# A decoder with 64-best cross attention: the order of work around the selection, the values in four parts, and the drive of a recurrence

## The chip, the cores and the metric

The kernel runs on one core of one Trainium2 chip. The metric is the device time of one execution in microseconds; the time before is the median of three runs. Beside it stands one execution taken by the hardware profiler.

## The reference, cut to what matters

The program is a decoder of four layers on `x` (4 x 512 x 256) with a context `ctx_1024` (4 x 1601 x 256). Each layer has self-attention, cross attention and a feed-forward part. Two places are changed.

The first is the cross attention of layer 1: 16 heads of width 16, low-rank projections of rank 128, and a softmax over the 64 best of 1601 scores of each query:

```
q, k, v = (inp @ U) @ V + b                    # rank 128, then 16 heads of 16
scores  = q @ k.T * 16 ** -0.5                 # 512 x 1601 for a batch and head
vals, idx = top_k(scores, 64)
attn = zeros.at[rows, idx].set(softmax(vals))  # 0 for all other keys
out  = (attn @ v) merged over heads, then another low-rank product
```

The second is a small recurrence inside the attention part of layer 0. It makes eight steps, with `ctx`, the attention's output, the same in all of them:

```
u  = tanh(ctx @ w_ctx + xs @ w_x + b_inl)
vs = vs + 0.1 * (u - xs - vs)
xs = xs + 0.1 * vs
```

## The kernel before, in words

TensorE multiplies, ScalarE evaluates functions and copies out of PSUM, VectorE and GpSimd do elementwise work, SP issues most DMAs. Each stage writes one program for each engine; the order on an engine is the order in which its program is written, and semaphores join them.

**The 64-best stage** (`best_keys_stage`, from L796) goes over 256 tiles: 4 batches x 16 heads x 4 tiles of 128 queries. For one tile, number n, the steps are these:

- TensorE writes the scores, 128 x 1601, into four PSUM banks (L1073).
- VectorE takes the eight greatest of each of 17 segments (MAX8, L1232), then the greatest of these candidates (`first`). From the greatest of all it makes `negmax` (L1224), upon which ScalarE evaluates the exponentials of the tile, straight from PSUM (L1194). The scores' banks are free after that. On the candidates VectorE goes on with rounds: MATCH_REPLACE8 (L1250) takes away the last eight found and MAX8 finds the next eight, until it has the 56th greatest, the `edge`. The rounds are numbered by k from 1 to 12, and between them stand the segments of tile n+1, from round 5 on.
- ScalarE turns the edge into an exponential (L1169), and evaluates the Sign of all exponentials against it (`count_below`, L1176); their sum, `balance`, tells how many lie above. GpSimd multiplies exponentials by these signs (`below`, L993).
- Two tiles later in its own order VectorE finds the eight greatest of the products (L1263), picks with `wanted` and `balance` the one that is the 64th of the tile (`pick_last`, L1270, with an accumulator), and makes of it the bound (`bound_it`).
- ScalarE evaluates the Sign against that bound (`check`, L1183), and GpSimd multiplies exponentials by it (`keep`, L987): these are the weights, `probs`.
- TensorE turns them in two halves of 8 and 5 blocks (L1086) through two PSUM banks, ScalarE copies each half to `probsT` (`copy_turned`, L1163), and when all four tiles of a head are there, TensorE multiplies them by the values in one block of 52 matmuls of 128 x 32 (L1100), which are 104 rows in the trace. ScalarE copies the output (L1211), TensorE turns it (L1107), and VectorE divides by the sum (`keep_output`).

The order in one iteration n: on TensorE the scores of n, an output's turning, the values of a head, the turns of tile n-4, and then products for later heads and batches; on ScalarE the exponentials of n, `count_below` of n-1, copies of those products, the first turned copy of n-3, `check` of n-2, the second turned copy of n-3, an output copy. On GpSimd `below`, `keep`, and the splitting of projected keys and queries into three bf16 parts (four instructions in a row).

The products for later heads and batches (the dictionary `during`) are: turning the context and x, low-rank products (`low_k`, `low_v`, `low_q`), keys and queries (`k`, `q`) which GpSimd splits and SP stores to DRAM, and values (`v`). What the first head needs of keys and queries is made ahead of the loop (`beginning`); all other products stand in iterations, sometimes several in one. SP loads keys and queries back for two heads at a time, with twelve DMAs.

**The recurrence** (`recurrence_stage`, L1555 to L1605) has 32 turns, 8 steps x 4 batches. In a turn TensorE first adds `drive` (that is `ctx @ w_ctx + b_inl`) into PSUM by two products with the identity (L1571), then four products with the state (L1576); ScalarE evaluates the tanh from PSUM (L1605), and VectorE makes speed, state and rest (L1588, L1590, L1594), each 128 x 1024.

Of the kernel before, what the change touches and what calls it, by code (L numbers as in the profile page):

```python
# [792 lines left out]
TOP, BEST_SCALE = 64, 0.25  # L793


def best_keys_stage(core, ctx_in, best, up, down, bq, bk, bv, v, bufs):  # L796
# [9 lines left out]
    LAG, EXPS = 3, best.exps.shape[1]  # L806
# [9 lines left out]
    halves = [(0, 8), (8, MT - 8)]  # L816
    CHUNKS = [(c, min(4, MT - c)) for c in range(0, MT, 4)]
    chunk = lambda c: slice(c * BANK, min(M, (c + 1) * BANK))
# [3 lines left out]
    def keys_first(b, fs):  # L822
        out = []
        for c in range(len(CHUNKS)):
            out += [("turn_ctx", b, c, 0), ("turn_ctx", b, c, 1), ("low_k", b, c)] + [("k", b, f, c) for f in fs]
        return out

    def values_after(b):
        out = []
        for c, (t, n) in enumerate(CHUNKS):  # L830
            out += [("low_v", b, c)] + [("v", b, t + i) for i in range(n)]
        return out

    beginning = [("turn_x", 0, 0), ("turn_x", 0, 1), ("low_q", 0), ("q", 0, 0)] + keys_first(0, (0,))
    during = {}

    for c in range(len(CHUNKS)):
        during[c] = [("k", 0, 1, c)]
    for i, name in enumerate(values_after(0)):
        during.setdefault(4 + i // 5, []).append(name)  # L840
    during[TT + LAG + 2] = [("q", 0, 1)]
    for b in range(1, B):
        for i, name in enumerate([("turn_x", b, 0), ("turn_x", b, 1), ("low_q", b), ("q", b, 0), ("q", b, 1)] + keys_first(b, (0, 1)) + values_after(b)):
            during.setdefault(PER * (b - 1) + 12 + i, []).append(name)
    heads_out = {TT * (i + 1) + LAG + 1: i for i in range(B * HB - 1)}
# [3 lines left out]
    order = beginning + [name for n in sorted(during) for name in during[n]]  # L849
# [6 lines left out]
    bank_of = {name: core.bank(i % BANKS if i < FIRST else 7) for i, name in enumerate(order)}  # L856

    last_bank, before_in_bank = None, {}
    for i, name in enumerate(beginning):
        before_in_bank[name] = order[i - BANKS] if i >= BANKS else None  # L860
        if i % BANKS == 7:
            last_bank = name
    for n in range(N + LAG + 3):
        if n - 1 in heads_out:
            before_in_bank["output", heads_out[n - 1]] = last_bank
            last_bank = ("output", heads_out[n - 1])
        for name in during.get(n, []):
            before_in_bank[name] = last_bank
            last_bank = name
    before_in_bank["output", B * HB - 1] = last_bank  # L870

    GROUP = 2
    loads = {}
    for g in range(2, N // (TT * GROUP)):
        loads.setdefault(TT * GROUP * (g - 1), []).append(g)
    stored_before = lambda b, f: [split.at[name] for name in [("k", b, f, c) for c in range(len(CHUNKS))] + [("q", b, f)]]

    with stage(nc, "context_loaded_0", "context_loaded_1", "made_ready", "made_copied", "split_step", "stored_0", "stored_1", "v_stored_0", "v_stored_1",
               "keys_loaded_0", "keys_loaded_1", "scores_ready", "maximum_ready", "edge_ready", "edge_exp_ready", "exp_ready", "below_ready",
               "below_taken", "counted", "probs_ready", "checked", "probs_turned", "turned_copied", "values_ready", "output_copied",  # L880
               "output_turned", "out_kept", "segment_step", "round_step", "last_ready", "bound_ready", "wanted_ready", "dve_step") as (
            block, context_loaded_0, context_loaded_1, made_ready, made_copied, split_step, stored_0, stored_1, v_stored_0, v_stored_1,
            keys_loaded_0, keys_loaded_1, scores_ready, maximum_ready, edge_ready, edge_exp_ready, exp_ready, below_ready,
            below_taken, counted, probs_ready, checked, probs_turned, turned_copied, values_ready, output_copied,
            output_turned, out_kept, segment_step, round_step, last_ready, bound_ready, wanted_ready, dve_step):
        context_loaded, stored, v_stored, keys_loaded = (context_loaded_0, context_loaded_1), (stored_0, stored_1), (v_stored_0, v_stored_1), (keys_loaded_0, keys_loaded_1)

        @block.sync
        def _(sp):
            chunks_loaded = [0]  # L890

            def load_chunk():
                i = chunks_loaded[0]
                if i >= len(CHUNKS) * B:
                    return
                b, c = divmod(i, len(CHUNKS))
                t, n = CHUNKS[c]
                if i >= 2:

                    sp.wait_ge(made_ready, at["turn_ctx", (i - 2) // len(CHUNKS), (i - 2) % len(CHUNKS), 1])  # L900
                if n > 1:
                    sp.dma_start(bufs.rows[:, i % 2, 0:n], ctx_in[b, t * P:(t + n) * P].rearrange("(t p) d -> p t d", p=P)).then_inc(context_loaded[i % 2], 16)
                else:
                    sp.dma_start(bufs.rows[0:M - t * P, i % 2, 0], ctx_in[b, t * P:M]).then_inc(context_loaded[i % 2], 16)
                chunks_loaded[0] += 1

            def store(name):
                s = split.at[name] - 1
                b, f = name[1], name[2]
# [7 lines left out]
            def store_values(b):  # L917
                sp.wait_ge(made_copied, at["v", b, MT - 1])
                sp.dma_start(best.v_kept[b], v[:, b % 2]).then_inc(v_stored[b % 2], 16)

            def load(g):
                b, f = divmod(g, HB // GROUP)
                f = f * GROUP * dh // P
                for place in range(2):
                    last = max((s for s in stored_before(b, f) if (s - 1) % 2 == place), default=0)
                    if last:
                        sp.wait_ge(stored[place], 16 * PARTS * ((last - 1) // 2 + 1))
                if g >= 2:

                    sp.wait_ge(scores_ready, TT * GROUP * (g - 1))  # L930
                h = GROUP * g % HB
                for r, parts in enumerate(stack):
                    rows = slice(r * dh, (r + 1) * dh)
                    sp.dma_start(best.ks[rows, g % 2], best.k_parts[parts[0], :, b, h:h + GROUP]).then_inc(keys_loaded[g % 2], 16)
                    sp.dma_start(best.qs[rows, g % 2], best.q_parts[parts[1], :, b, h:h + GROUP]).then_inc(keys_loaded[g % 2], 16)

            def after(name):
                if name[0] in "kq":
                    store(name)
                if name[0] == "turn_ctx" and name[3] == 1:  # L940
                    load_chunk()
                if name[0] == "v" and name[2] == MT - 1:
                    store_values(name[1])

            load_chunk()
            load_chunk()
            for name in beginning:
                after(name)
            load(0)
            load(1)  # L950
            for n in range(N + LAG + 3):
                for name in during.get(n, []):
                    after(name)
                for g in loads.get(n, []):
                    load(g)
# [5 lines left out]
        def _(pool):  # L961
            done = [0]

            def step(instruction):
                done[0] += 1
                instruction.then_inc(split_step, 1)
                pool.wait_ge(split_step, done[0])

            def divide(name):
                s = split.at[name] - 1  # L970
                n = S if name[0] == "q" else wide(name[3])
                whole, part = bufs.whole[:, s % 2, 0:n], lambda r: bufs.parts[:, s % 2, r, 0:n]
                pool.wait_ge(made_copied, at[name])
                if s >= 2:

                    pool.wait_ge(stored[s % 2], 16 * PARTS * (s // 2))
                step(pool.tensor_copy(part(HIGH), whole))
                step(pool.tensor_tensor(whole, whole, part(HIGH), ALU.subtract))
                step(pool.tensor_copy(part(MIDDLE), whole))
                step(pool.tensor_tensor(part(LOW), whole, part(MIDDLE), ALU.subtract))  # L980

            def keep(n):
                pool.wait_ge(checked, n + 1)
                if n >= 1:

# [15 lines left out]
            for n in range(N + 1):  # L1001
                if n < N:
                    below(n)
# [2976 lines left out]
```

## Time and profile before

| | before |
|---|---|
| median of three runs, us (lowest, highest) | 7052.21 (7048.14, 7064.8) |
| the profiled execution's own time, us | 7064.62 |
| its span, us | 7062.9 |
| mean granted TensorE clock | 0.799 |
| busy share: TensorE, VectorE, ScalarE, GpSimd | 73%, 60%, 45%, 35% |
| first and last start of the 64-best exponentials, us | 2238.3, 4644.3 |

The span is the time from the first to the last instruction of the profiled execution. Times in rows count from its start. The busy shares are means over some dozens of stages with different limits, so they don't tell what bounds the changed one.

### The profile page before, as it was taken

The page shows a single profiled execution, that of the slowest core. Times are in us where ns is not written, and L with a number is a line of the kernel's source. Part 1 is how long each engine was busy: PE and PEld are TensorE (multiplying, and loading weights), DVE is VectorE, ACT ScalarE, POOL GpSimd, SP SyncE. Part 2 cuts the span into 40 slices and gives each one's busy share as a digit, 9 for nine tenths or more (in the row PEclk, how much of TensorE's full clock was granted, in tenths as well). Part 3 has the DMA queues.
Part 4 walks back from the last instruction along what each step waited for, and adds up shares of the span by engine and source line. Part 5 has one row for each costly group of instructions (what it writes and reads, how often), then busy time and mean ns, then how long its engine had stood idle before and what let it go on. Part 6 is the DMA issues. An engine that isn't in the chain of part 4 may idle for free. (4 is left out here: it accounts for less than half of the span.)

```text
span 7062.9 us, 87813 instructions
## 1 busy us (share of the span) xinstructions
PE 5181.2 (73%) x28910; PEld 2821.8 (40%) x28965; DVE 4230.3 (60%) x14153; ACT 3156.3 (45%) x4529; POOL 2504.8 (35%) x1257
## 2 busy tenths in 40 slices
PE   4898899997485666567566655559955476888887
PEld 2444433332243444444444444436653343333324
DVE  3554444444454788888888888851244356666652
ACT  1522122222153677777777777732201231555551
POOL 1001244545102676677677666630011002000000
PEclk7999999998596666676667666669967787999998
DMA  5200000000421110011010000010011513222200
GB/s 107 38 1 0 32 10 10 1 1 2 75 38 48 31 35 21 10 30 23 22 26 20 26 10 10 10 37 1 0 43 37 88 24 72 56 56 35 41 10 25
DMA packets 160758, 205.06 MB, mean 29 GB/s; under 512 B 42599, under 2 KB 142126, under 8 KB 157486
## 3 DMA queue, kind: packets, MB, share of 16 engines
q1 hardware_dynamic: 133294, 157.97, 10.2%
q10 hardware_dynamic: 27008, 41.47, 3.9%
q8 instruction: 231, 3.78, 0.2%
q14 instruction: 225, 1.84, 0.1%
HBM read 143.04 MB, written 55.49 MB: 28 GB/s over the span
## 5 line engine op out<-in xcount | busy, mean ns | idle before, releaser
L1232 DVE MAX8 l_candidates<-psum 128x8 f32<-128x95 f32 (+1 forms) x4352 | 886.8, 248 | 336.9 <-PE psum L1073 336.4
L987 POOL TENSOR_TENSOR l_probs<-l_exps,l_kept_signs 128x1601 f32<-128x1601 f32 x256 | 800.7, 3128 | 498.2 <-ACT l_kept_signs L1183 497.8
L1086 PE MATMUL psum<-ident,l_probs 128*128 128x128 f32 (+1 forms) x3328 | 704.2, 373 | 307.6 <-ACT l_probsT L1163 288.1
L993 POOL TENSOR_TENSOR l_below<-l_exps,l_signs 128x1601 f32<-128x1601 f32 x256 | 801.2, 3130 | 241.7 <-ACT l_signs L1176 238.0
L1073 PE MATMUL psum<-l_ks,l_qs 96*128 96x512 bf16 (+1 forms) x1024 | 364.3, 505 | 537.8 <-ACT l_exps L1194 520.1
L1086 PEld LDWEIGHTS psum<-ident,l_probs 128*128 128x128 f32 (+1 forms) x3328 | 548.8, 194 | 445.8 <-ACT l_probsT L1163 376.2
L1163 ACT ACTIVATE l_probsT<-psum 128x1024 f32<-128x1024 f32 (+1 forms) x512 | 439.4, 858 | 611.8 <-PE psum L1086 611.8
L3811 ACT ACTIVATE l_ring<-psum 128x512 f32<-128x512 f32 (+1 forms) x832 | 468.2, 596 | 315.3 <-PE psum L3750 314.6
L3890 DVE TENSOR_REDUCE l_maxima<-psum 128x2 f32<-128x800 f32 (+1 forms) x512 | 481.5, 987 | 154.4 <-PE psum L3716 152.8
L1914 POOL TENSOR_TENSOR l_sums<-l_sums,l_ring 128x1024 f32<-128x1024 f32 x192 | 450.9, 2349 | 287.3 <-ACT l_ring L2032 285.8
L1263 DVE MAX8 l_next_best<-l_below 128x8 f32<-128x1601 f32 x256 | 465.9, 1820 | 40.3 <-POOL l_below L993 40.3
L2032 ACT ACTIVATE l_ring<-psum 128x1024 f32<-128x1024 f32 (+1 forms) x208 | 213.0, 1024 | 615.6 <-PE psum L1994 615.6
L1194 ACT ACTIVATE l_exps<-psum,l_negmax 128x1601 f32<-128x1601 f32 x256 | 409.8, 1601 | 42.5 <-DVE l_negmax L1224 42.5
L1073 PEld LDWEIGHTS psum<-l_ks,l_qs 96*128 96x128 bf16 x1024 | 107.9, 125 | 796.7 <-ACT l_exps L1194 558.8
L1176 ACT ACTIVATE l_signs<-l_exps,l_edge_exp 128x1601 bf16<-128x1601 f32 x256 | 418.2, 1634 | 8.5
L1183 ACT ACTIVATE l_kept_signs<-l_exps,l_bound 128x1601 bf16<-128x1601 f32 x256 | 416.1, 1625 | 0.0
L2573 ACT ACTIVATE l_ring<-psum 128x512 f32<-128x512 f32 (+1 forms) x480 | 261.1, 567 | 297.6 <-PE psum L2526 291.0
L2619 DVE TENSOR_REDUCE l_maxima<-psum 128x4 f32<-128x1024 f32 (+4 forms) x260 | 268.0, 1057 | 201.1 <-PE psum L2488 194.7
L2094 DVE TENSOR_REDUCE l_maxima<-psum 128x2 f32<-128x802 f32 (+1 forms) x256 | 244.7, 987 | 227.8 <-PE psum L1960 226.0
L3750 PE MATMUL psum<-l_qs,l_ks 99*128 99x512 bf16 (+1 forms) x832 | 315.6, 405 | 77.9 <-ACT l_ring L3811 34.1
L3716 PE MATMUL psum<-l_ks,l_qs 96*128 96x400 bf16 (+1 forms) x1024 | 284.4, 362 | 50.6 <-DVE l_recip L3894 22.5
L1250 DVE MATCH_REPLACE8 l_candidates<-l_first,l_candidates 128x34 f32<-128x34 f32 (+4 forms) x1536 | 319.2, 208 | 0.3
(586 smaller groups left out, 9567.3 us busy)
## 6 DMA issues: line engine op xcount, KB each, us to landing
l_ks<-l_k_parts SPq DMA_DIRECT2D x192, 100.1 KB, 3.2
l_ks<-l_k_parts SPq DMA_DIRECT2D x96, 200.1 KB, 7.1
l_k_parts<-l_parts SPq DMA_DIRECT2D x144, 128.0 KB
l_ks<-l_k_parts ACTq DMA_DIRECT2D x54, 256.0 KB, 8.5
l_q_parts<-l_parts SPq DMA_DIRECT2D x96, 128.0 KB
l_ctx_rows<-ctx_dram SPq DMA_DIRECT2D x8, 1536.0 KB
l_qs<-l_q_parts ACTq DMA_DIRECT2D x36, 256.0 KB, 16.4
l_v_kept<-l_v SPq DMA_DIRECT2D x4, 1872.0 KB, 6.7
```

The lines of the kernel that those rows point to most:

```text
L987: pool.tensor_tensor(best.probs[:], best.exps[:, n % EXPS], bufs.kept_signs[:], ALU.mult).then_inc(probs_ready, 1)
L993: pool.tensor_tensor(best.below[:], best.exps[:, n % EXPS], bufs.signs[:], ALU.mult).then_inc(below_ready, 1)
L1073: last = t_.matmul(core.psum[:, chunk(c)], best.qs[0:ROWS, g % 2, h % GROUP, q * P:(q + 1) * P], best.ks[0:ROWS, g % 2, h % GROUP, chunk(c ...
L1086: last = t_.transpose(core.psum[0:r, 4 * BANK + j * P:4 * BANK + (j + 1) * P], best.probs[:, (kt + j) * P:(kt + j) * P + r], core.ident[:])
L1163: nc.scalar.activation(best.probsT[:, kt:kt + count, q * P:(q + 1) * P], core.psum[:, 4 * BANK:4 * BANK + count * P].rearrange("p (k n) -> ...
L1176: nc.scalar.activation(bufs.signs[:], best.exps[:, n % EXPS], ACT.Sign, scale=-1.0 - 2.0 ** -20, bias=bufs.edge_exp[:, n % 2:n % 2 + 1], a ...
L1183: nc.scalar.activation(bufs.kept_signs[:], best.exps[:, n % EXPS], ACT.Sign, bias=bufs.bound[:, n % 2:n % 2 + 1], accum_out=best.wrong[:, ...
L1232: vec.max(bufs.candidates[:, n % 2, i * BEST:(i + 1) * BEST], core.psum[:, c:c + w]).then_inc(segment_step, 1)
L1263: vec.max(bufs.next_best[:], best.below[:]).then_inc(below_taken, 1)
L1914: pool.tensor_tensor(sums[0:r, g % 2], sums[0:r, g % 2], ring[0:r, e % RING], ALU.add).then_inc(summed, 1)
L3811: nc.scalar.activation(ring[0:r, e % RING], core.bank(4 + e % 2)[0:r], ACT.Exp, scale=SCALE).then_inc(exp_ready, 1)
L3890: last = vec.reduce_max(maxima[:, g % 2, q, h, half], bank[:, :, 0:widths[half]], AX.X)
```

## The change

In the 64-best stage:

- TensorE: in iteration n (from -1) the scores of n+1 come first, then the first half of turning tile n-3, one part of a head's values (in two iterations of four, parts 0 and 2), at most one product of `during`, the second half of the turning, the other part of the values (1 and 3), an output's turning. The four parts are 4, 3, 3 and 3 of the 13 key blocks, so 16, 12, 12 and 12 matmuls, and lie in iterations 4i+7 and 4i+8 for head i.
- ScalarE: exponentials of n, second turned copy of n-4, an output copy, `count_below` of n-1, first turned copy of n-3, `check` of n-2, and the copy of a product last.
- VectorE: `pick_last` goes. In its place `look_beyond` writes seven numbers (2.0 or 0) behind the products, from `wanted` (now seven numbers) and `balance`; the eight greatest are then found among 1608 instead of 1601, and the eighth of them is the 64th of the tile. It stands in round 11, for tile n-1, and waits for the count of that tile.
- GpSimd: `probs` has two buffers, and of a splitting one of its four instructions is issued per iteration.
- SP: keys and queries are loaded for one head at a time, with twelve DMAs. The first context's rows are loaded all at once into space that `probsT` (now six slots) uses later; the context of batch 0 is loaded and turned again for its second half of heads.
- The values of batch 0 are made in `beginning`, ahead of the first scores. `during` holds 143 products, one in an iteration; 24 of them are wide low-rank products.
- Outputs are turned into bank 6 instead of 7.

In the recurrence, turns of odd batches drop the two identity products; VectorE adds `drive` instead, from PSUM to SBUF, and ScalarE evaluates the tanh in place in SBUF. A function for a rare case (`exact_tile_stage`) is only re-indexed; it isn't executed here.

```diff
+    quarters = [range(0, 4), range(4, 7), range(7, 10), range(10, MT)]
...
-            for n in range(N + LAG + 3):
-                if n < N:
-                    scores(n)
-                if n - 1 in heads_out:
-                    turn_output(heads_out[n - 1])
-                if n - 2 - LAG >= 0 and (n - 2 - LAG) % TT == TT - 1:
-                    values((n - 2 - LAG) // TT)
-                if 0 <= n - 1 - LAG < N:
-                    turn(n - 1 - LAG)
-                for name in during.get(n, []):
-                    make(name)
-            turn_output(B * HB - 1)
+            for n in range(-1, END):
+                if n + 1 < N:
+                    scores(n + 1)
+                if 0 <= n - TURN < N:
+                    turn(n - TURN, 0)
+                values_at(n, 0)
+                values_at(n, 2)
+                if n in during:
+                    make(during[n])
+                if 0 <= n - TURN < N:
+                    turn(n - TURN, 1)
+                values_at(n, 1)
+                values_at(n, 3)
+                i = heads_at(n, LAST_TURNED + 2)
+                if i is not None:
+                    turn_output(i)
...
-                if 1 <= n <= N:
-                    count_below(n - 1)
-                for name in during.get(n, []):
-                    copy_made(name)
-                if 0 <= n - LAG < N:
-                    copy_turned(n - LAG, 0)
-                if 2 <= n <= N + 1:
-                    check(n - 2)
-                if 0 <= n - LAG < N:
-                    copy_turned(n - LAG, 1)
-                if n >= LAG + 1 and (n - LAG) % TT == 0:
-                    i = (n - LAG) // TT - 1
+                if 0 <= n - TURN - 1 < N:
+                    copy_turned(n - TURN - 1, 1)
+                i = heads_at(n, LAST_TURNED + 2)
+                if i is not None:
                     act.wait_ge(values_ready, i + 1)
                     if i >= 1:
                         act.wait_ge(output_turned, i)
                     nc.scalar.copy(best.output[0:OUT], core.bank(6)[0:OUT, 0:P]).then_inc(output_copied, 1)
+                if 0 <= n - EDGE < N:
+                    count_below(n - EDGE)
+                if 0 <= n - TURN < N:
+                    copy_turned(n - TURN, 0)
+                if 0 <= n - BOUND < N:
+                    check(n - BOUND)
+                if n in during:
+                    copy_made(during[n])
...
+                if n >= 2:
+
+                    act.wait_ge(beyond_ready, n - 1)
...
+            def look_beyond(n):
+
+                dve.wait_ge(counted, n + 1)
+                if n == 0:
+                    dve.wait_ge(wanted_ready, BEST - 1)
+                else:
+                    dve.wait_ge(below_taken, n)
+                vec.tensor_scalar(best.below[:, M:M + BEST - 1], bufs.wanted[:], bufs.balance[:, n % 2:n % 2 + 1], 2.0, ALU.is_gt, ALU.mult).then_inc(beyond_ready, 1)
...
+                    if k == 1 and n >= BOUND:
+                        take_below(n - BOUND)
+                    if k == 2 and n >= BOUND:
+                        bound_it(n - BOUND)
+                    if k == 2 * ROUNDS - 1 and n >= EDGE:
+                        look_beyond(n - EDGE)
...
+            def add_drive(i):
+                s, b = turns[i]
+                dve.wait_ge(products_ready, i + 1)
+                if s:
+
+                    dve.wait_ge(speed_ready, i - B + 1)
+                v.tensor_tensor(u[:, b], pair(b), drive[:, b], ALU.add).then_inc(driven, 1)
+
             for i, (s, b) in enumerate(turns):
+                if i + 1 < len(turns) and not under(turns[i + 1][1]):
+                    add_drive(i + 1)
```

## Rows read from the trace of the kernel before

**Rows 1.** The loop's stretch: start, us, PE/PEld/DVE/ACT/POOL busy, PE clock, DMA share, GB/s.
```profile
2238.00:4644.00 2406.00, 1536.14 (x11308) 1014.85 (x11308) 2051.41 (x10574) 1746.38 (x2237) 1686.70 (x647) 0.64 0.08 21
```

**Rows 2.** Waits in the loop: waited for, us in total, times, longest us.
```profile
ACT l_probsT L1163 <- PE psum L1086: 596.3, 244, 6.4
...
DVE l_candidates L1232 <- PE psum L1073: 336.4, 80, 49.3
```

**Rows 3.** Timeline at a head's end: start, us, engine, line, operation, [idle before].
```profile
3278.39 4.91 PE L1100 MATMUL psum<-l_probsT,l_v 128*32 128x128 f32 x104
...
3290.91 0.59 DVE L1232 MAX8 l_candidates<-psum 128x8 f32<-128x95 f32 x3 [4.88 <-PE psum L1073]
```

**Rows 4.** The exponentials of all tiles: lowest/median/highest ns, first and last start.
```profile
L1194 ACT ACTIVATE l_exps<-psum,l_negmax x256: 1592/1596/1620, 2238.3 to 4644.3; 128x1601 f32<-128x1601 f32 x128
```

**Rows 5.** The picking: its form (lowest/median/highest ns), and the timeline at the loop's end.
```profile
L1270 DVE SCALAR_TENSOR_TENSOR l_picked<-l_wanted,l_balance,l_next_best x256: 226/927/3235, 2255.9 to 4660.9; 128x8 f32<-128x8 f32 x128
...
4652.76 3.25 POOL L987 TENSOR_TENSOR l_probs<-l_exps,l_kept_signs 128x1601 f32<-128x1601 f32 x1 [1.87 <-ACT l_kept_signs L1183]
4652.79 3.23 DVE L1270 SCALAR_TENSOR_TENSOR l_picked<-l_wanted,l_balance,l_next_best 128x8 f32<-128x8 f32 x1
```

**Rows 6.** Timeline in two other stages: short operations with one input, beside GpSimd.
```profile
391.64 0.55 DVE L1706 TENSOR_SCALAR l_spread<-l_moments 128x4 f32<-128x4 f32 x1
...
859.88 2.35 POOL L1914 TENSOR_TENSOR l_sums<-l_sums,l_ring 128x1024 f32<-128x1024 f32 x1 [0.60 <-ACT l_ring L2032]
860.70 1.57 DVE L2060 CAST l_max_parts<-l_largest 128x8 bf16<-128x8 f32 x1
```

**Rows 7.** Timeline: turns of a tile, a low-rank product of 512 columns, the first scores.
```profile
3262.30 1.95 PE L1086 MATMUL psum<-ident,l_probs 128*128 128x128 f32 x8
...
2188.83 3.78 PE L266 MATMUL psum<-xT,l_up_q 128*128 128x512 f32 x4 [0.68 <-ACT xT L1134]
2233.48 1.52 PE L1073 MATMUL psum<-l_ks,l_qs 96*128 96x512 bf16 x4 [17.49 <-DMA l_qs<-l_q_parts]
```

**Rows 8.** Timeline of VectorE over one tile that has no stall.
```profile
3278.56 0.59 DVE L1232 MAX8 l_candidates<-psum 128x8 f32<-128x95 f32 x3 [0.37 <-PE psum L1073]
...
3281.79 0.42 DVE L1232 MAX8 l_candidates<-psum 128x8 f32<-128x95 f32 x2
...
3282.98 0.15 DVE L1224 TENSOR_SCALAR l_negmax<-l_first 128x1 f32<-128x1 f32 x1
...
3285.83 0.20 DVE L1250 MATCH_REPLACE8 l_candidates<-l_first,l_candidates 128x51 f32<-128x51 f32 x1
```

**Rows 9.** ScalarE and GpSimd in one tile of the loop, then two lines grouped.
```profile
3266.82 0.69 ACT L1163 ACTIVATE l_probsT<-psum 128x640 f32<-128x640 f32 x1
3267.40 1.59 ACT L1194 ACTIVATE l_exps<-psum,l_negmax 128x1601 f32<-128x1601 f32 x1
3269.21 1.63 ACT L1176 ACTIVATE l_signs<-l_exps,l_edge_exp 128x1601 bf16<-128x1601 f32 x1
3271.01 3.25 POOL L993 TENSOR_TENSOR l_below<-l_exps,l_signs 128x1601 f32<-128x1601 f32 x1 [0.99 <-ACT l_signs L1176]
...
L993 POOL TENSOR_TENSOR l_below<-l_exps,l_signs 128x1601 f32<-128x1601 f32 x256 | 801.2, 3130 | 241.7 <-ACT l_signs L1176 238.0
...
L1211 ACT COPY l_output<-psum 128x128 f32<-128x128 f32 x62 | 16.4, 265 | 0.0
```

**Rows 10.** Timeline in the recurrence: a turn on TensorE, an operation on VectorE.
```profile
436.08 1.88 PE L1571 MATMUL psum<-l_drive,ident 128*128 128x512 f32 x4
437.79 3.60 PE L1576 MATMUL psum<-l_state,l_w_x 128*128 128x512 f32 x8
441.23 1.88 PE L1571 MATMUL psum<-l_drive,ident 128*128 128x512 f32 x4
...
474.64 1.23 DVE L1590 SCALAR_TENSOR_TENSOR l_state<-l_speed,l_state 128x1024 f32<-128x1024 f32 x1
475.90 1.23 DVE L1594 SCALAR_TENSOR_TENSOR l_rest<-l_speed,l_state 128x1024 f32<-128x1024 f32 x1
```

More of the change, by code:

```diff
@@ L842, in best_keys_stage @@
[L842 to L845, printed above, removed]
+    PASSES, SPLIT = 1 + B, PARTS_STEPS
+    batch_of = lambda p: max(p - 1, 0)
+    beginning = [("turn_x", 0, 0), ("turn_x", 0, 1), ("low_q", 0), ("turn_ctx", 0, 0, 0), ("turn_ctx", 0, 0, 1), ("q", 0, 0)]
@@ L848, in best_keys_stage @@
+    during = spread(1, 0)
+    for p in range(2, PASSES):
+        during.update(spread(p, max(max(during) + 1, PER * (p - 2) + 10)))
     made, split = Counted(), Counted()
-    order = beginning + [name for n in sorted(during) for name in during[n]]
+    order = beginning + [during[n] for n in sorted(during)]
     for name in order:
@@ L870, in best_keys_stage @@
[L870 to L886, printed above, removed]
@@ new lines, in best_keys_stage @@
+    before_in_bank, last_in_bank = {}, {}
+    for i, name in enumerate(order):
+        bank = i % BANKS if i < FIRST else 7
+        before_in_bank[name] = last_in_bank.get(bank)
+        last_in_bank[bank] = name
+    splits_at = {n: name for n, name in during.items() if name[0] in "kq"}
+    chunks = [(p, c) for p in range(1, PASSES) for c in range(len(CHUNKS))]
+    heads_at = lambda n, behind: (n - behind) // TT if n >= behind and (n - behind) % TT == 0 and (n - behind) // TT < B * HB else None
@@ L1089, in values, with turn @@
-            def values(i):
-                b, h = divmod(i, HB)
-                pe.wait_ge(turned_copied, len(halves) * TT * (i + 1))
-                if h == 0:
-                    pe.wait_ge(made_copied, at["v", b, MT - 1])
-                if i >= 1:
-                    pe.wait_ge(output_copied, i)
-                for kt in range(MT):
+            def turn(n, i):
+                if i == 0:
+                    pe.wait_ge(probs_ready, n + 1)
+                kt, count = halves[i]
+                e = len(halves) * n + i
+                if e >= 1:
+                    pe.wait_ge(turned_copied, e)
+                for j in range(count):
+                    r = kt_rows(M, kt + j)
+                    last = t_.transpose(core.psum[0:r, 4 * BANK + j * P:4 * BANK + (j + 1) * P], best.probs[:, n % 2, (kt + j) * P:(kt + j) * P + r], core.ident[:])
+                last.then_inc(probs_turned, 1)
@@ L1131, in copy_made @@
                     c, f = name[2:]
-                    last = nc.scalar.copy(bufs.ctxT[:, f, chunk(c)], bank[:, 0:wide(c)])
+                    last = nc.scalar.copy(ctxT_of(p, c)[:, f], bank[:, 0:wide(c)])
                 elif what == "turn_x":
@@ L1136, in copy_made @@
                     c = name[2]
-                    last = nc.scalar.copy(bufs.low[:, chunk(c)], bank[:, 0:wide(c)])
+                    last = nc.scalar.copy(low_of(what[-1], p, c), bank[:, 0:wide(c)])
                 elif what == "low_q":
@@ L1187, in _ @@
                 copy_made(name)
-            for n in range(N + LAG + 1):
+            for n in range(END):
                 if n < N:
@@ L1355, in _ @@
                 r = kt_rows(M, kt)
-                last = nc.tensor.matmul(core.bank(6)[0:32, 0:P], vg[0:r, kt], best.probsT[0:r, kt, 0:P], start=(kt == 0), stop=(kt == MT - 1))
+                last = nc.tensor.matmul(core.bank(6)[0:32, 0:P], vg[0:r, kt], best.probsT[0:r, 0, kt], start=(kt == 0), stop=(kt == MT - 1))
             last.then_inc(values_ready, 1)
@@ L1387, in _ @@
             dve.wait_ge(scores_copied, 1)
-            source = best.below[:]
+            source = best.below[:, 0:M]
             for i in range(TOP // BEST):
@@ L1566, in _ @@
             for i, (s, b) in enumerate(turns):
-                if s:
-                    pe.wait_ge(tanh_ready, i - B + 1)
-                for f in range(DT):
-                    nc.tensor.matmul(pair(b)[:, f], core.ident[:], drive[:, b, f], start=True, stop=False)
+                if under(b):
+                    if s:
+                        pe.wait_ge(tanh_ready, i - B + 1)
+                    for f in range(DT):
+                        nc.tensor.matmul(pair(b)[:, f], core.ident[:], drive[:, b, f], start=True, stop=False)
                 if s:
@@ L1575, in _ @@
                     for k in range(DT):
-                        last = nc.tensor.matmul(pair(b)[:, f], w_x[:, k, f * P:(f + 1) * P], state[:, b, k], start=False, stop=(k == DT - 1))
+                        last = nc.tensor.matmul(pair(b)[:, f], w_x[:, k, f * P:(f + 1) * P], state[:, b, k],
+                                                start=(k == 0 and not under(b)), stop=(k == DT - 1))
                 last.then_inc(products_ready, 1)
```

427 lines of the change are left out of this document (222 added, 205 removed).

## The prediction

> **What bounds the kernel now.** I read the page first, then the table by stretches, then the waits, a timeline and the rows of single lines inside one stretch. The changed loop over 256 tiles lasts 2406 us of the span; in it VectorE is busy 2051 us (85%), and TensorE is granted 0.64 of full speed [rows 1]. Between the levels 1.2 and 2.4 GHz, 0.64 means 72% of the time at the lower one. The waits say what VectorE's other 15% are: 336 us for the scores' bank, in 80 waits, of which the longest is 49.3 us; and ScalarE waits 596 us for turned weights [rows 2]. The timeline of one head's end shows where the first comes from: all products with the values stand in one block of 4.91 us on TensorE, and a little later VectorE stands idle 4.88 us at the first segment of a tile [rows 3]. The block delays the turns, ScalarE's queue stands at a turned copy, the exponentials behind it come late, so the scores, which need their bank, come late too. So the loop goes at VectorE's pace, plus one such stall in four tiles. The exponentials run from 2238.3 to 4644.3 us [rows 4]: 2406 us over 255 steps, 9.44 us a tile.
>
> A second thing is to be seen in VectorE's own rows. The picking (L1270, 128x8) takes 226 ns at least, 927 in the median and 3235 at most; at the loop's end it starts 0.03 us after a multiplication on GpSimd and ends with it [rows 5]. So VectorE's short operation waits inside its own row until GpSimd's current one is over. This is no matter of two tensor inputs alone: a TENSOR_SCALAR of 128x4 and a CAST of 128x8, with one input from SBUF to SBUF, show it too: the cast lies at 860.70 to 862.27, GpSimd's addition ends at 862.23; the 0.55 us of the other are far too long for four elements [rows 6].
>
> **The change part by part.** *Values in four parts, scores first, ScalarE's new order.* The 104 products of a head go in parts of 32, 24, 24 and 24 over two tiles, 1.1 to 1.5 us each by 4.91/104 a product [rows 3], behind the next scores. They stay on TensorE and in no one's way: with the scores (1.52), thirteen turns (1.95 for eight, so 3.2 [rows 7]) and two parts (2.6) it has 7.3 us of work in a tile. The stall of a head goes.
>
> What is late next? Picking goes, but `look_beyond` comes: a TENSOR_SCALAR of seven floats, SBUF to SBUF, that waits for the count of the signs. The trace before has no odd count; its neighbours with four and eight are held [rows 6], while the one-element maximum takes 0.15 us [rows 8]. I take it as held. The place is what matters: its count is also what starts GpSimd's `below`, and VectorE gets to it (last but one of its rounds) while `below` runs. So each tile becomes a ring, in which the rows lie start to start [rows 8, 9]:
> - exponentials to signs, with the edge between, as before: 3267.40 to 3269.21, 1.81 us
> - the second turned copy, now put between them: 3266.82 to 3267.40, 0.58
> - signs to GpSimd's start: 1.80
> - GpSimd's `below`, mean 3.13, to whose end VectorE is held
> - VectorE's rest of the tile, two segments, edge, two segments, first round, maximum: 3281.79 to 3283.13, 1.34, upon which the next exponentials start.
>
> That is 8.66 us; the copy of a head's output (0.27, one in four tiles [rows 9]) now also stands ahead of the signs: 8.73. Over 255 steps 2226 us, 180 less than today. If seven elements are not held, the operation costs some 0.1 us, and the ring is open (first rival).
>
> The Trainium skill (GPSIMD Engine Reference, Specifications) has GpSimd sharing its SBUF interfaces with VectorE, in contention with two SBUF inputs or a two-port mode; VectorE: DVE Perf Modes (Mode 2×_2P) lets an odd outer count into that mode if source and destination agree, as seven and seven do. By this rule the new operation is held and the sum stays; with even counts only, the time would be the first rival's. No row here shows an odd count.
>
> *Products for later heads and batches (`during`).* They now go one in a tile, 143 of them, and ScalarE copies them last. Behind exponentials (1.59), scores (1.52) and a first half of turns (1.95), a low product of 3.78 ends 8.9 us after the exponentials began [rows 7, 9], its copy (bounded by the 0.69 of the 640 columns) at 9.5: 0.8 late against 8.73. Of 24 wide lows 13 stand behind a part of the values too (1.3), and push the scores by some 0.5 more: 2.6 late. 34 lighter ones behind a part of the values (5.06 + 1.3 + half a low's 3.78 + a copy of 0.69 = 8.9, and handovers) are late by some 0.3. 11 x 0.8 + 13 x 2.6 + 34 x 0.3 = 53 us, all of it at the lower clock; times 0.72, 38; I take 40, between 0 (all at the upper clock, where these rows halve) and 54.
>
> *Splitting, loads and buffers.* GpSimd's splits go a quarter per tile: it is busy 1687 of 2406 us [rows 1], 6.6 of 8.73 us a tile, and a quarter fits between its two multiplications; without that room it would delay `below`, in the ring. SP issues twelve loads a head where it issued as many for two: DMA is busy 8% [rows 1], and a load has a head's time, 35 us, to land; behind a late store it would hold up the first scores of a head. I cost both at nothing. The wait of the second signs for `look_beyond` is met a tile ahead. A double `probs` takes a wait off GpSimd that the ring doesn't hold.
>
> *Start and end.* Seventeen products of the first batch's values stand ahead of the first scores, but TensorE waits 17.49 us there today for the queries' load [rows 7], and the same products leave the loop. I take +5, between 0 and +25 (seventeen at up to 1.5 us, nothing hidden); the end saves 5 (0 to 10), as two copies and the picking leave the last tiles. Together nothing.
>
> *Recurrence.* Turns of odd batches drop two wide identity products. A turn takes 5.15 us (436.08 to 441.23), 1.71 of it these [rows 10]. A pair of turns costs TensorE 10.30 today and 8.59 afterwards. VectorE then has three operations for each turn and the new addition, seven of 1.23 with some 0.03 between: 8.82, a little over TensorE's, so VectorE sets the pair. 16 pairs x (10.30 - 8.82) = 24 us; bounds 20 (0.04 us more at each of seven handovers, 4 in all) and 27 (TensorE's limit).
>
> Sum: 180 - 40 + 24 = 164 us. The profiled execution took 7064.6 us, so 6901 by it; the median of the runs lies 12 lower, at 7052.2, which gives **6888**. With all bounds in favour, 180 + 27 + 10 = 217, 6835; against, 180 - 54 + 20 - 25 = 121, 6931.
>
> **The rivals.** *Seven elements are not held.* Then VectorE's work sets the tile at the upper clock, 3278.56 to 3286.03 or 7.47 us [rows 8], and at the lower the scores' chain: exponentials 1.59, scores 1.52, VectorE from first segment to maximum 4.57 (3278.56 to 3283.13), three handovers of 0.1: 7.98. With 72% of the lower 7.84 a tile, 1999 us, 407 less. Late products then cost 0.9 more in each of 58 tiles, times 0.72: 40 + 32 + some 0 to 10, say 75. 407 - 75 + 24 = 356: 6696. For it: one-element operations are never held, and seven is odd. Against: neighbours on both sides are.
>
> *ScalarE's queue stands* (the slower side). The second turned copy now heads the queue, ahead of the signs that GpSimd and, by the ring, everyone waits for. If it isn't ready, each tile is longer by its wait: 0.64 us a tile (164/255) eats the gain, and half of today's wait for turned weights (596/256/2 = 1.17 us) gives 7052 - 164 + 298 = 7186. For it: it is today's longest wait on ScalarE. Against: the second half's turns (five, 1.2) can begin when the first half is copied, 0.58 + 1.81 + 1.63 + some 1.0 = 5.0 us after the exponentials of the tile before began, and end at 6.2, or behind a part of the values (5.1 + 1.5) at 7.8; the copy is wanted at 8.7 + 1.6 = 10.3. Only a part and a low together use that up.
>
> *No gain.* The delays of late products, summed over 143 tiles, are three times what I say, and a small wait of ScalarE eats the rest: within 21 us of 7052.
>
> **How the numbers follow.** Held 0.60, not held 0.27, no change 0.05, slower 0.08. 0.3% is 21 us, about what a measurement of this kernel tells from no change. The first two are faster: 0.87. The likeliest has its own range of 6835 to 6931. The whole range takes in the not-held case with about half of its late products (356 + 38 = 394, so 6658, rounded to 6650) and, above, the unfavourable bounds with half the spread of the runs (16.7 us): 6940. Nine tenths of 0.60 and of 0.27 lie in it, 0.78.
>
> **What would show it.** Right: TENSOR_SCALAR 128x7 rows of about 1 us that end with GpSimd's `below`; exponentials some 8.7 us apart in tiles without a product; VectorE's wait for the scores (336 us) nearly gone, less in sum than its held time; values in groups of 32 and 24; 64 identity instructions at L1571's successor instead of 128, sixteen additions of 128x1024 at 1.23, and the recurrence some 24 us shorter. Wrong: rows of 0.1 us for the seven elements and tiles under 8 us (first rival); ScalarE waiting for turns directly before the signs (second); a wait for the keys' load at a head's first scores.

## The result, and the profile after

The changed kernel takes 6858.4 us (median of four runs, 6853.8 to 6869.0) where the kernel before took 7057.2 beside it: a ratio of 0.972, with a 95% interval of 0.970 to 0.974. Forecast were 6888 from 7052, a saving of 164; measured are 199. The two profiled executions have spans of 7062.9 and 6853.7, 209 apart; by the first and the last rows of the stages these 209 lie here:

| stretch | before, us | after, us | saved | forecast |
|---|---|---|---|---|
| recurrence (first to last row of the stage) | 168.6 | 143.6 | 25.0 | 24 |
| 64-best stage, up to its first exponentials | 52.1 | 65.8 | -13.6 | -5 |
| first to last exponentials, 255 tiles | 2405.9 | 2219.7 | 186.2 | 180 - 40 |
| last exponentials to the stage's end | 40.2 | 36.2 | 4.0 | 5 |
| everything else | 4396.1 | 4388.4 | 7.7 | 0 |

The spans differ by 10 us more than the medians because the profiled execution of the kernel before lies at the top of its runs (7064.6) and that of the changed kernel near the bottom of its own (6855.4). The 7.7 us elsewhere are within that spread, and no run looks into them.

The loop of the changed kernel in the table by stretches (columns as in [rows 1]):

```profile
2223.50:4443.30 2219.80, 1377.92 (x11284) 915.51 (x11284) 2117.44 (x10319) 1764.86 (x2231) 1680.20 (x647) 0.72 0.08 23
```

VectorE is busy 2117 of 2220 us, 95% where it was 85%, but its busy time rose from 2051 to 2117 us. Below are the group of the old picking in the loop of the kernel before, the group of the new operation, the lines of the new operation and of the exponentials (lowest/median/highest ns, first and last start), and the waits of ScalarE and VectorE:

```profile
L1270 DVE SCALAR_TENSOR_TENSOR l_picked<-l_wanted,l_balance,l_next_best 128x8 f32<-128x8 f32 x253 | 227.1, 898 | 0.0
...
L1283 DVE TENSOR_SCALAR l_below<-l_wanted,l_balance 128x7 f32<-128x7 f32 x256 | 275.9, 1078 | 0.2 <-ACT l_signs L1214 0.2
...
L1283 DVE TENSOR_SCALAR l_below<-l_wanted,l_balance x256: 224/1109/2287, 2237.9 to 4452.9; 128x7 f32<-128x7 f32 x128
...
L1232 ACT ACTIVATE l_exps<-psum,l_negmax x256: 1594/1597/1605, 2223.6 to 4443.3; 128x1601 f32<-128x1601 f32 x128
```
```profile
ACT l_exps L1232 <- DVE l_negmax L1262: 300.9, 239, 3.7
...
ACT l_probsT L1198 <- PE psum L1108: 142.5, 174, 4.6
DVE l_candidates L1270 <- PE psum L1095: 126.2, 166, 62.9
```

Seven numbers take 1.08 us in the mean, 276 us in all; the picking took 0.90, and 0.08 more for its accumulator. So the sum of what VectorE is held changed little (0.98 and 1.08 us a tile), and what is new is where in the tile it lies. ScalarE's wait for turned weights fell from 596 to 143 us, VectorE's for the scores from 336 to 126, of which 49 and 63 are one wait ahead of the first tile [rows 2]. In their place ScalarE waits 301 us for VectorE's maximum, 239 times: VectorE's end of a tile is what releases the next. One tile of the loop shows the ring that the prediction described (timeline of all engines):

```profile
3155.75 1.59 ACT L1232 ACTIVATE l_exps<-psum,l_negmax 128x1601 f32<-128x1601 f32 x1 [0.92 <-DVE l_negmax L1262]
...
3157.24 0.70 ACT L1198 ACTIVATE l_probsT<-psum 128x640 f32<-128x640 f32 x1
...
3158.15 1.64 ACT L1214 ACTIVATE l_signs<-l_exps,l_edge_exp 128x1601 bf16<-128x1601 f32 x1
...
3159.95 3.02 POOL L1011 TENSOR_TENSOR l_below<-l_exps,l_signs 128x1601 f32<-128x1601 f32 x1 [0.97 <-ACT l_signs L1214]
...
3160.67 1.56 PE L1123 MATMUL psum<-l_probsT,l_v 128*32 128x128 f32 x32
...
3162.32 0.68 DVE L1283 TENSOR_SCALAR l_below<-l_wanted,l_balance 128x7 f32<-128x7 f32 x1
...
3163.76 0.86 PE L1123 MATMUL psum<-l_probsT,l_v 128*32 128x128 f32 x24
...
3164.11 0.15 DVE L1262 TENSOR_SCALAR l_negmax<-l_first 128x1 f32<-128x1 f32 x1
3164.29 1.60 ACT L1232 ACTIVATE l_exps<-psum,l_negmax 128x1601 f32<-128x1601 f32 x1 [0.28 <-DVE l_negmax L1262]
```

GpSimd's `below` ends at 3162.97, the seven numbers at 3163.00, the maximum at 3164.26, and the next exponentials start at 3164.29, 8.54 us after the last. The same holds in the other tiles: of the 254 rows of the seven numbers inside the loop, 253 start within `below` and end 0.02 to 0.03 us behind it. Two parts of the values lie inside the tile and delay nothing. In the later part of the loop the tiles repeat as 8.55, 8.55, 8.92 and 8.77: `below` takes 3.02 us in the first two and 3.23 in the others, and the third holds the output copy (0.17) too.

### The profile page after: what moved, and what is told of

Its sections match the earlier page's. It is cut to its first block and busy times, and to the rows that moved or that the text cites. A ratio compares the mean times of both kernels' runs of the same rounds, so it can differ in the third digit from the quotient of the medians.

```text
span 6853.7 us, 88384 instructions
## 1 busy us (share of the span) xinstructions
PE 5016.3 (73%) x28888; PEld 2720.4 (40%) x28943; DVE 4307.3 (63%) x13913; ACT 3183.0 (46%) x4541; POOL 2497.3 (36%) x1256
## 3 DMA queue, kind: packets, MB, share of 16 engines
q8 instruction: 231, 3.78, 0.2%
## 5 line engine op out<-in xcount | busy, mean ns | idle before, releaser
L1095 PE MATMUL psum<-l_ks,l_qs 96*128 96x512 bf16 (+1 forms) x1024 | 325.5, 461 | 741.9 <-ACT l_exps L1232 741.4
L1108 PE MATMUL psum<-ident,l_probs 128*128 128x128 f32 (+1 forms) x3328 | 677.6, 363 | 118.2 <-ACT l_probsT L1198 107.4
L1108 PEld LDWEIGHTS psum<-ident,l_probs 128*128 128x128 f32 (+1 forms) x3328 | 532.4, 190 | 287.1 <-ACT l_probsT L1198 172.7
L1288 DVE MAX8 l_next_best<-l_below 128x8 f32<-128x1608 f32 x256 | 467.5, 1826 | 3.4 <-POOL l_below L1011 3.0
```

The lines of the kernel that those rows point to most:

```text
L1095: last = t_.matmul(core.psum[:, chunk(c)], best.qs[0:ROWS, g % 2, q * P:(q + 1) * P], best.ks[0:ROWS, g % 2, chunk(c)], start=True, stop=True)
L1108: last = t_.transpose(core.psum[0:r, 4 * BANK + j * P:4 * BANK + (j + 1) * P], best.probs[:, n % 2, (kt + j) * P:(kt + j) * P + r], core.i ...
L1288: vec.max(bufs.next_best[:], best.below[:]).then_inc(below_taken, 1)
```

## The experiments

Each is the changed kernel with one edit (two with two edits), timed beside the kernel before on one chip; ratios are to that kernel. The changed kernel's own ratio is 0.972. The kernel before took 7057 to 7067 us in these comparisons, so the difference of two medians from different comparisons can be off by some 10 us.

**The seven numbers on GpSimd.**

```diff
 # GpSimd, behind below(n)
+            def look_beyond(n):
...
+                pool.tensor_scalar(best.below[:, M:M + BEST - 1], bufs.wanted[:], bufs.balance[:, n % 2:n % 2 + 1], 2.0, ALU.is_gt, ALU.mult).then_inc(beyond_ready, 1)
 # VectorE
-                    if k == 2 * ROUNDS - 1 and n >= EDGE:
-                        look_beyond(n - EDGE)
...
```

What isn't shown is one more wait of VectorE, in the last tile only.

> The changed kernel with one edit: the seven numbers are written by GpSimd, right behind its multiplication `below`, instead of by VectorE. Theory (the ring): VectorE no longer waits for the end of `below` in each tile, so the tile falls from 8.70 us to VectorE's own work and the scores' chain, 7.5 to 8.0 us; 255 tiles give 180 us, of which late products take back some 50: 6858 - 130 = 6728, between 6660 and 6780. Rival: the 1.08 us in the rows of the seven elements hide a wait that VectorE would have elsewhere (for `below` itself or for ScalarE): then the tile stays within 0.1 us of 8.70 and the time within 25 us of 6858.

Measured: 6647.0 us, ratio 0.941 (0.940 to 0.943). Its exponentials, and the operation where it now is:

```profile
L1238 ACT ACTIVATE l_exps<-psum,l_negmax x256: 1582/1595/1608, 2223.0 to 4220.8; 128x1601 f32<-128x1601 f32 x128
...
L1016 POOL TENSOR_SCALAR l_below<-l_wanted,l_balance 128x7 f32<-128x7 f32 x251 | 84.6, 337 | 0.0
```

1997.8 us over 255 steps, 7.83 a tile instead of 8.70; GpSimd needs 0.34 us for the seven numbers and has room for it. The hold was the price, and it lay in the ring. The gain is larger than expected (the time lies 13 us under the stretch): a tile behind the last product takes 7.73 us, 0.97 less where 0.7 was counted, and the tiles up to it take 7.88, so the products cost some 26 us at most, not 50. This kernel is the fastest of all, 3.1% under the changed one.

**The seven numbers in round 6 instead of 11, still on VectorE.**

```diff
-                    if k == 2 * ROUNDS - 1 and n >= EDGE:
+                    if k == 6 and n >= EDGE:
                         look_beyond(n - EDGE)
```

> The changed kernel with the seven numbers still written by VectorE, but in round 6 of the tile instead of 11. There VectorE arrives about when ScalarE's signs end, some 4.0 us after the exponentials began, and GpSimd's `below` starts at 4.2. If what costs is to be held until GpSimd's instruction ends, VectorE now waits a few tenths for the count, gets in ahead of GpSimd, and is not held: rows of 0.1 us instead of 1.08, tiles of 7.7 to 8.0 us, 6858 less 150 to 220: 6640 to 6710. Rival 1: the operation itself, wherever it stands on VectorE, takes its 1.08 us: within 25 us of 6858. Rival 2: it comes a little too late there, behind the start of `below`, and is held for all of it, 3.1 us in each tile: 9 us a tile or more, above 6930.

Measured: 7509.2 us, ratio 1.063 (1.061 to 1.065). The operation's group, and VectorE and GpSimd in one tile:

```profile
L1283 DVE TENSOR_SCALAR l_below<-l_wanted,l_balance 128x7 f32<-128x7 f32 x236 | 752.7, 3189 | 55.3 <-ACT l_signs L1214 49.8
```
```profile
3999.14 3.29 DVE L1283 TENSOR_SCALAR l_below<-l_wanted,l_balance 128x7 f32<-128x7 f32 x1 [0.33 <-ACT l_signs L1214]
3999.19 3.23 POOL L1011 TENSOR_TENSOR l_below<-l_exps,l_signs 128x1601 f32<-128x1601 f32 x1 [3.85 <-ACT l_signs L1214]
...
4006.32 1.59 ACT L1232 ACTIVATE l_exps<-psum,l_negmax 128x1601 f32<-128x1601 f32 x1 [3.33 <-DVE l_negmax L1262]
```

By the rows VectorE did get there first, by 0.05 us here and by 0.04 to 0.05 in 251 of 256 tiles, and it didn't help: its row ends at 4002.43 and GpSimd's at 4002.42. It is held for the whole of `below`, with six rounds still to do: 3.9 us from there to the next exponentials, and tiles of 11.3 us. The second rival's time came true, but not its reason: the recorded start was ahead of GpSimd's and not behind. The ring's arithmetic holds in this other form: the hold can end no earlier than `below`, and what VectorE has left to do after it is added to each tile.

**The picking of the kernel before, in the second round of the next tile but one.**

```diff
-                    if k == 2 and n >= BOUND:
-                        bound_it(n - BOUND)
-                    if k == 2 * ROUNDS - 1 and n >= EDGE:
-                        look_beyond(n - EDGE)
+                    if k == 2 and n >= BOUND:
+                        pick_last(n - BOUND)
+                    if k == 3 and n >= BOUND:
+                        bound_it(n - BOUND)
```

> The changed kernel with the picking of the kernel before in place of the seven numbers: the 128x8 operation with an accumulator stands in the second round of the tile after, the bound in the third. Ring theory: what costs is the place, inside `below`; the picking comes some 2.2 us after the exponentials, when GpSimd's `keep` (until about 1.7 to 2.4) is nearly over, so it is held by 0 to 0.3 us and the ring is open: 7.8 to 8.2 us a tile, 6700 to 6790. Rival: the picking is held as in the kernel before, 0.9 us in the middle, and adds an operation: within 25 us of 6858 or above.

Measured: 6696.4 us, ratio 0.948 (0.946 to 0.949); 8.05 us a tile.

```profile
L1285 DVE SCALAR_TENSOR_TENSOR l_picked<-l_wanted,l_balance,l_next_best x256: 226/786/2931, 2244.6 to 4296.3; 128x8 f32<-128x8 f32 x128
```

The time is 4 us under the expected stretch, which an open ring gives, but the reason was half wrong: the picking is still held, 0.79 us in the median, and 225 of its 256 rows end with GpSimd's `keep`. In the timeline beside it one ends at 3607.23, GpSimd's `keep` at 3607.21, and the first segments, which wait for the scores, begin at 3607.88: the hold lies early in the tile, by an instruction that isn't in the ring, and ahead of a wait. So replacing the picking cost 162 us (6858 - 6696), though VectorE is held in both (rows of 0.74 us in the mean here, 1.08 there): the other edits gained more than the change as a whole shows.

**The values in one block ahead of the turns.**

```diff
+                for part in range(len(quarters) if i is not None else 0):
+                    values(i, part)
                 if 0 <= n - TURN < N:
                     turn(n - TURN, 0)
-                values_at(n, 0)
-                values_at(n, 2)
```

> The changed kernel with the values undone: all four parts of a head stand in one block, ahead of the turns of its tile, where the kernel before has them. Theory: once a head the first turned copy comes late, ScalarE stands, `check` and the next exponentials come late: at the lower clock 3.2 + 4.9 + 1.95 + 1.0 + 1.6 = 12.6 us behind the exponentials instead of 8.6, so 4 us a head, 260 us in 64 heads; at the upper clock nearly nothing. With 50 to 70% of the lower: 130 to 180 us more, 6990 to 7040. Rival: the ring has enough room to swallow the block, and what the change gains comes from elsewhere (picking, products): within 40 us of 6858.

Measured: 7026.1 us, ratio 0.994 (0.992 to 0.996). The wait of ScalarE for turned weights is back, and the block with the turns behind it:

```profile
ACT l_probsT L1197 <- PE psum L1108: 335.9, 189, 5.4
```
```profile
3605.04 4.71 PE L1123 MATMUL psum<-l_probsT,l_v 128*32 128x128 f32 x104
3609.69 1.10 PE L1108 MATMUL psum<-ident,l_probs 128*128 128x128 f32 x8
```

168 us, 2.6 a head: in the later tiles one in four takes 11.3 us instead of 8.55. Without the parts the change as a whole keeps 0.6%.

**Block and picking both back.** Edits as in the two above.

> The changed kernel with both the values in one block ahead of the turns and the picking of the kernel before, so that ScalarE's order, the products one in a tile, the loads, the start and the recurrence are what is left of the change. If the two edits simply add (168 more and 162 less), 6864 within 15. Theory: they don't. A ring of 8.7 us in every tile has slack that swallows part of the block; with the ring open a tile of 8.05 has less of it, so the block costs 3.3 to 4 us a head instead of 2.6: 6700 + 64 x 3.3 to 4 = 6905 to 6955. Either way it stays under the kernel before by 100 us or more, of which the recurrence is 25 and the first eight tiles with the start some 30.

Measured: 6897.8 us, ratio 0.977 (0.975 to 0.979). It misses the expected stretch by 7 us at the lower end, but the two don't add: the time lies 34 us over the sum of both, more than the 15 allowed (by the exponentials of the traces, first to last, 43). With the ring open the block costs 201 us (6898 - 6696), 3.1 a head, where the closed ring showed 168. What is left of the change is 162 us under the kernel before: 25 in the recurrence, some 30 in the first eight tiles (111 us in the kernel before, where products for the first batch crowd them, 67 after, less 14 of the start), and the rest, some 107, in the loop, where ScalarE's order, the second `probs` buffer, the loads and the products one in a tile changed together; no run takes these apart, so what each is worth stays open.

**The count of signs ahead of the second turned copy.**

```diff
+                if 0 <= n - EDGE < N:
+                    count_below(n - EDGE)
                 if 0 <= n - TURN - 1 < N:
                     copy_turned(n - TURN - 1, 1)
...
-                if 0 <= n - EDGE < N:
-                    count_below(n - EDGE)
```

> The changed kernel with ScalarE's order partly undone: the count of signs directly behind the exponentials, the second turned copy (and the output's copy) behind it. The ring alone says: 0.58 us less in every tile, 8.12 on average, 148 us less, 6710. The rival: the turned copy stands first because TensorE's next turns wait for it. Then the first half of turns starts at 4.2 instead of 2.2 us after the exponentials, its copy ends some 7.2, `check` some 8.8, and ScalarE's own queue sets 8.8 us a tile at the lower clock (7.9 at the upper): between 6750 and 6900, with ScalarE waiting for the first half of turns before its copy in every tile.

Measured: 6907.5 us, ratio 0.978 (0.977 to 0.980). The ring alone would have made it faster; it is slower by 49, which is the rival's direction and 7 us above its stretch. One tile on ScalarE:

```profile
4004.18 1.58 ACT L1232 ACTIVATE l_exps<-psum,l_negmax 128x1601 f32<-128x1601 f32 x1
...
4005.98 1.63 ACT L1214 ACTIVATE l_signs<-l_exps,l_edge_exp 128x1601 bf16<-128x1601 f32 x1
...
4007.61 0.68 ACT L1198 ACTIVATE l_probsT<-psum 128x640 f32<-128x640 f32 x1
4010.41 1.02 ACT L1198 ACTIVATE l_probsT<-psum 128x1024 f32<-128x1024 f32 x1 [2.12 <-PE psum L1108]
4011.33 1.63 ACT L1221 ACTIVATE l_kept_signs<-l_exps,l_bound 128x1601 bf16<-128x1601 f32 x1
...
4012.94 1.59 ACT L1232 ACTIVATE l_exps<-psum,l_negmax 128x1601 f32<-128x1601 f32 x1
```

The copy at 4007.61 frees the bank for the next turns, whose copy then comes 2.12 us late; the exponentials at 4012.94 wait for nothing but their own queue: 8.76 us in this tile, from ScalarE. The loss lies in the tiles with products: up to the tile with the last of them the mean is 9.03 us, and the 73 tiles behind it take 8.55, less than the 8.70 of the changed kernel.

**Both: GpSimd and the count first.**

> Both edits: the seven numbers on GpSimd (alone 6647) and the count of signs ahead of the second turned copy (alone 6907). If the two add, 6647 + 49 = 6696. Theory: with the count first it is no longer the ring that sets the tile but ScalarE's own queue, which stands for the turns (395 us in the loop where it stood 142); opening the ring then gives little or nothing: 8.5 to 8.9 us a tile, 6810 to 6910.

Measured: 6905.3 us, ratio 0.976 (0.974 to 0.978): what it was without GpSimd's edit, and inside the stretch of the theory. ScalarE waits for turns 242 times:

```profile
ACT l_probsT L1204 <- PE psum L1114: 440.9, 242, 2.1
```

So the bound has moved from the ring to ScalarE's queue. In the changed kernel the early copy is what keeps that queue out of the way, and it is worth 258 us (6905 - 6647) once the ring is open.

**The recurrence of the kernel before.** The whole function is put back.

> The changed kernel with the recurrence of the kernel before (all turns add the drive by products with the identity). By the spans of the stage in the two traces, 168.6 and 143.6 us, and nothing beside it: 25 us more, 6883, between 6873 and 6893. Rival: part of it is given back by the stage behind (a lower granted clock, or loads that then come later), then under 15 us more.

Measured: 6885.8 us, ratio 0.974 (0.973 to 0.976). The medians are 27 apart, but the two ratios' intervals overlap, so the times alone don't resolve it. The stage does: 168.6 us with the old function, 143.6 with the new, where the group of the identity products has half its rows and the additions take VectorE's next place:

```profile
L1611 PE MATMUL psum<-l_drive,ident 128*128 128x512 f32 x64 | 30.1, 593 | 1.2 <-PEq L47 1.2
L1631 DVE TENSOR_TENSOR l_xT_all<-psum,l_drive 128x1024 f32<-128x1024 f32 x16 | 19.6, 1226 | 12.6 <-PE psum L1617 11.9
```

The stage behind gives nothing of it back: the loop takes 2220.2 us there and 2219.7 here.

## Why the prediction was right, and where it was not

The time lies in the likeliest case's own range (6835 to 6931), and its mechanism is shown: VectorE held to the end of `below`, once in each tile, with the ring around it. Removing the hold removes it (6647 us). One term, the late products, was too dear by 36 us, and the start too cheap by 9; the two partly cancel.

- *Values, the head's stall*: gone, as forecast; putting the block back costs 168 us.
- *Held or not*: held, mean 1.08 us against "about 1", in 253 of 254 tiles to the end of `below`. The Trainium skill's rule (VectorE: DVE Perf Modes, Mode 2×_2P: an odd outer count is allowed if source and destination agree), with the sharing in GPSIMD Engine Reference, Specifications, agrees with these rows, which have seven elements in and out.
- *The ring*: 8.73 forecast, 8.70 measured. Each piece lies within 0.1 us of the row it was taken from, but for the output copy (0.17 start to start, not 0.27).
- *Late products*: the term that failed. 40 us were forecast; from the ninth tile on, the tiles' excess over the repeating 8.55, 8.55, 8.92, 8.77 sums to 4 us. Two things were wrong. First, the prediction multiplied by the mean share of the lower clock in the kernel before, 0.72, but the long products mostly ran at the upper. (The share itself fell to 56%, by the granted 0.72 of the changed loop; with it the sum would still be 30.) Of the 24 that are 512 wide, low-rank products of keys, values and queries, three took 3.4 to 3.5 us from first start to last end, all others 1.9 to 2.9, not 3.78. One tile with a low and a part of the values:

```profile
3582.05 0.86 PE L1123 MATMUL psum<-l_probsT,l_v 128*32 128x128 f32 x24
3583.78 0.86 PE L1095 MATMUL psum<-l_ks,l_qs 96*128 96x512 bf16 x4 [0.86 <-ACT l_exps L1232]
3584.63 1.09 PE L1108 MATMUL psum<-ident,l_probs 128*128 128x128 f32 x8
3585.65 0.86 PE L1123 MATMUL psum<-l_probsT,l_v 128*32 128x128 f32 x24
3586.45 1.98 PE L266 MATMUL psum<-l_ctxT,l_up_k 128*128 128x512 f32 x4
```

  Scores at 0.86 and turns at 1.09 against 1.52 and 1.95 [rows 7] say that the whole tile ran at 2.4 GHz; the low ended at 3588.43, 6.3 us after the tile's exponentials.

  Second, it added up rows end to end that overlap. In a tile where scores, turns and low do take the long times, nothing is late either:

```profile
3495.22 1.59 ACT L1232 ACTIVATE l_exps<-psum,l_negmax 128x1601 f32<-128x1601 f32 x1 [0.76 <-DVE l_negmax L1262]
...
3496.87 1.52 PE L1095 MATMUL psum<-l_ks,l_qs 96*128 96x512 bf16 x4 [3.29 <-ACT l_exps L1232]
3498.20 1.95 PE L1108 MATMUL psum<-ident,l_probs 128*128 128x128 f32 x8
3499.94 3.43 PE L266 MATMUL psum<-l_ctxT,l_up_k 128*128 128x512 f32 x4
...
3503.40 0.59 ACT L1171 COPY l_low_k<-psum 128x512 f32<-128x512 f32 x1 [0.59 <-PE psum L266]
3503.99 1.60 ACT L1232 ACTIVATE l_exps<-psum,l_negmax 128x1601 f32<-128x1601 f32 x1
```

  The low starts 4.72 us after the exponentials, not 5.06, and ends at 8.15, not 8.9; behind its copy the next exponentials start at 8.77, as in the later tiles of that place without a product. So none of the eleven wide products without a part of the values made its tile late (0.8 each in the sum), and of the thirteen behind a part four did, by 0.4 to 0.9 us (2.6 each in the sum). In all, eleven tiles were late by more than 0.1 us, the worst by 0.9.
- *Start*: -5 forecast, -13.6 measured. The values' products ran mostly at the lower clock there, 40 us of TensorE from the first of them to the first scores where the forecast's bound counted 25 (seventeen at 1.5), with only 17.5 us of waiting to hide in. In the first eight tiles, where the kernel before had these products, 44 us were saved, which the prediction didn't list by itself.

```profile
2187.10 3.78 PE L266 MATMUL psum<-l_exps,l_up_v 128*128 128x512 f32 x4
...
2218.73 1.50 PE L1095 MATMUL psum<-l_ks,l_qs 96*128 96x512 bf16 x4 [0.55 <-ACT l_v L1188]
```

- *Recurrence*: 24 forecast, 25.0 measured.
- *Rivals*: "not held" would have been 6696 by the sum; the kernel that removes the hold took 6647. That its tile of 7.83 us equals the forecast 7.84 is luck: the 7.84 were without late products and at 72% of the lower clock, while the 7.83 hold the products and come at a granted 0.74, 52% of the lower, with which the same two tiles give 7.73. The late products cost some 26 us there, not 75. "ScalarE's queue stands" was rightly not the case, but it is one reordering away, as the count-first kernels show.

## What to carry to other kernels

When an operation is replaced, look at where the new one stands as well as at what it costs: seven numbers cost a microsecond per tile because they stood on VectorE beside GpSimd's longest instruction, inside the loop's ring, and 0.34 us outside it on GpSimd itself. Write the ring down start to start and check every edit on it, then check the queues that lie just under it: opening the ring gained 211 us with the copy first, and 2 with the count first. A mean clock share must not be multiplied onto single instructions; read the level in the rows where such instructions stand, and add up distances from start to start, as rows of one engine overlap.

## What the runs showed of the hardware

A VectorE operation of this kind (seven numbers, SBUF to SBUF) isn't made safe by a row that starts ahead of GpSimd's: with a recorded start 0.05 us earlier it was still held to the end of GpSimd's instruction, 3.29 us. Whether so short a lead means that it came first, the rows can't tell, and no run gives the seven numbers a longer one. In the changed kernel neither one-element operations (0.15 us in all 256 rows of the maximum, 253 of which start inside a GpSimd instruction) nor MAX8 over 1608 elements (1.81 to 1.84 us) were held beside the same GpSimd instructions.
